# Attention's rows reloaded inside the experts' block, weights behind them, unread products in the last batch, slots by scalar compares

**Trace summary.** How to read it: one execution, slowest core, us unless ns; L and a number is a source line. 1 busy time by engine, 2 the same in 40 slices (tenths; PEclk the granted TensorE clock), 3 DMA queues, 4 the chain that set the end, 5 groups by cost and what they waited for, 6 DMA issues and landing times. The chain is left out here.

```text
span 1139.5 us, 21145 instructions
## 1 busy us (share of the span) xinstructions
PE 955.2 (84%) x7856; PEld 701.3 (62%) x7856; DVE 648.3 (57%) x1256; ACT 457.0 (40%) x801; POOL 189.4 (17%) x270
## 2 busy tenths in 40 slices
PE   2069889959999985999995689989988657999997
PEld 2069757624444444999995345555555445999996
DVE  6999477689999955444431644444444255333331
ACT  1046345568888841333332133333333321333331
POOL 3600000000000001222223122221222101222221
PEclk9999989979999996999998899999999966999999
DMA  2000230001120192011111930000000071111110
GB/s 53 0 1 0 73 158 1 0 1 38 37 74 37 57 387 94 29 38 35 33 34 43 409 142 1 2 0 0 0 0 1 1 288 33 35 34 39 39 28 1
DMA packets 18657, 64.76 MB, mean 57 GB/s; under 512 B 5949, under 2 KB 10175, under 8 KB 13600
## 3 DMA queue, kind: packets, MB, share of 16 engines
q1 hardware_dynamic: 12720, 48.09, 11.0%
q0 software_dynamic: 4512, 10.46, 3.3%
q10 hardware_dynamic: 1360, 5.34, 1.2%
HBM read 55.39 MB, written 10.45 MB: 58 GB/s over the span
## 5 line engine op out<-in xcount | busy, mean ns | idle before, releaser
L1517 ACT ACTIVATE moe1c_hid<-moe1c_h_ps,moe1c_wa 128x128 f32<-128x128 f32 x192 | 54.9, 368 | 139.4 <-PE moe1c_h_ps L1608 139.4
L1517 ACT ACTIVATE moe0c_hid<-moe0c_h_ps,moe0c_wa 128x128 f32<-128x128 f32 x184 | 52.6, 368 | 124.4 <-PE moe0c_h_ps L1608 124.4
L1608 PEld LDWEIGHTS moe1c_h_ps<-moe1c_xt,moe1c_wa 128*128 128x128 f32 x768 | 91.7, 196 | 2.9 <-issue 1.8
L546 PE MATMUL s4b_prod<-s4b_vd,s4b_cw 128*64 128x64 f32 x1024 | 60.3, 225 | 39.4 <-DVE s4b_cw L510 39.4
L1608 PE MATMUL moe1c_h_ps<-moe1c_xt,moe1c_wa 128*128 128x128 f32 x768 | 92.1, 279 | 1.2 <-DVE moe1c_xt L1462 1.2
L1854 DVE TENSOR_REDUCE attn_qk<-attn_s_ps 128x4 f32<-128x512 f32 x64 | 58.4, 955 | 59.0 <-PE attn_s_ps L2041 59.0
L1608 PEld LDWEIGHTS moe0c_h_ps<-moe0c_xt,moe0c_wa 128*128 128x128 f32 x736 | 88.2, 197 | 2.9 <-issue 1.8
L1608 PE MATMUL moe0c_h_ps<-moe0c_xt,moe0c_wa 128*128 128x128 f32 x736 | 88.6, 280 | 1.2 <-DVE moe0c_xt L1462 1.2
L1622 PE MATMUL moe1c_y_ps<-tower_w_all,moe1c_hid 128*128 x384 | 86.7, 379 | 0.0
L546 PEld LDWEIGHTS s4b_prod<-s4b_vd,s4b_cw 128*64 128x64 f32 x1024 | 60.1, 141 | 39.8 <-issue 39.8
L1622 PE MATMUL moe0c_y_ps<-room,moe0c_hid 128*128 x368 | 83.1, 379 | 0.0
(11 more groups left out here) (454 smaller groups left out, 1752.9 us busy)
## 6 DMA issues: line engine op xcount, KB each, us to landing
tower_w_all<-f_w SPq DMA_DIRECT2D x9, 1028.0 KB, 17.4
tower_w_all<-f_w SPq DMA_DIRECT2D x9, 1024.0 KB, 22.6
big<-f_w SPq DMA_DIRECT2D x8, 1028.0 KB, 12.9
room<-f_w SPq DMA_DIRECT2D x8, 1024.0 KB, 4.7
rows<-tower_h ACTq DMA_DIRECT2D x2, 2080.0 KB, 9.7
big<-a_neg SPq DMA_DIRECT2D x1, 4096.0 KB, 17.9
tower_h<-h_mid SPq DMA_DIRECT2D x1, 1792.0 KB, 10.8
moe_b_all<-f_b SPq DMA_DIRECT2D x1, 1152.0 KB, 6.8
```

The costliest lines, as they stand in the source:

```text
L546: last = nc.tensor.matmul(prod[hf][rows, g, :], cw[:, hf, k, g, :], vd[:, hf, m, g].rearrange("p k a -> p (k a)"), start=k == 0, stop=k == 3)
L1517: nc.scalar.activation(hid[:, par, m], h_ps[par][:, m], gelu, bias=wa[:, par, DC * FF + m:DC * FF + m + 1]).then_inc(hid_ready, 1)
L1608: last = mm(h_ps[par][:, m], wa[:, par, c * FF + m * P:c * FF + (m + 1) * P], xt[:, par, c], start=c == 0, stop=c == DC - 1)
```

**Starting point.**

| | us |
|---|---|
| median of 3 runs | 1142.42 (1140.16 to 1145.21) |
| profiled execution, its own time | 1141.33 |
| its span | 1139.5 |
| PE busy | 955.2 (84%) |
| DVE busy | 648.3 (57%) |
| ACT busy | 457.0 (40%) |
| POOL busy | 189.4 (17%) |

**Computes.**

```python
def _L0_ffn_ref(x, switch_w, switch_b, w1, b1, w2, b2):        # first experts' layer, E = 8, F = 1024
    t = x.reshape(-1, d)
    route_prob = jax.nn.softmax(t @ switch_w + switch_b, axis=-1)
    route_prob_max = jnp.max(route_prob, axis=-1)
    routes = jnp.argmax(route_prob, axis=-1)
    for e in range(n_experts):
        y = jax.nn.gelu(t @ w1[e] + b1[e]) @ w2[e] + b2[e]
        out = jnp.where((routes == e)[:, None], y, out)
    out = out * route_prob_max[:, None]
...
def _L1_attn_ref(x, Wq, Wk, Wv, Wo):                            # 16 heads of 16, causal
    q, k, v = proj(Wq), proj(Wk), proj(Wv)
    q, k = _rope(q, pos, inv_freq), _rope(k, pos, inv_freq)
    scores = jnp.einsum('bhqd,bhkd->bhqk', q, k) / jnp.sqrt(d_k)
    scores = jnp.where(causal_mask, -jnp.inf, scores)
    out = jnp.einsum('bhqk,bhkd->bhqd', jax.nn.softmax(scores, axis=-1), v)
    return jnp.einsum('bsi,oi->bso', out, Wo)
...
h = _L0_tok_ref(..., x, 256)                                    # 8 x 256 tokens of 256
h = h + _L0_attn_ref(_layernorm(h), ...)                        # gated layer
h = h + _L0_ffn_ref(_layernorm(h), ...)                         # experts, one of 8 for each token
h = h + _L1_attn_ref(_layernorm(h), ...)                        # attention
h = h + _L1_ffn_ref(_layernorm(h), ...)                         # experts with capacity 256, second choice, shared fallback
```

**Patch.** SyncE issues the reload of `h` inside the block of the first experts' layer, as soon as the last scatters are done; attention's block starts the next layer's weights only when `h` and attention's own tables have landed. The clearing of `qk` moves from GpSimd to the front of VectorE's program. In the last batch of attention and in its finish, TensorE gets products that nobody reads. In both experts' layers, the table that marks each token's slot is built by 16 `tensor_scalar` compares of 128 elements a row, with a scalar in float32 per partition, instead of 4 `tensor_tensor` compares of 512; the computation of `owner` stands behind that of `from_row` and `to_row` instead of ahead of it.

```diff
--- before.py
+++ after.py
@@ -1128,7 +1128,7 @@
 
 
 def experts(nc, h_all, ident, tables, stage, rw, rb, router_loaded, capacity, groups, w1, w2, b2, gelu,
-            rows, result, y, y_stored, spent, w1_early=None, w2_early=None):
+            rows, result, y, y_stored, spent, w1_early=None, w2_early=None, reload=None):
 
 
 
@@ -1174,6 +1174,7 @@
             dest = sb("dest", [P, NT], I32)
             part_i = sb("part_i", [P, 2, NT], I32)
             part = sb("part", [P, 2, NT], BF16)
+            low_f = sb("low_f", [P, NT])
             slot_h = sb("slot_h", [P, NT, P], BF16)
             block_h = sb("block_h", [P, NT, NBLK], BF16)
             ids = sb("ids", [P, NT, 2, NBLK], BF16)
@@ -1232,6 +1233,12 @@
                     sp.dma_start(w2_all[:, e].rearrange("p m d -> p (m d)"), w2[e]).then_inc(w2_loaded, 16)
                 for done_with in spent:
                     sp.sem_clear(done_with)
+                if reload is not None:
+                    sp.wait_ge(rows_stored, 16)
+                    for par in range(2):
+                        sp.wait_ge(y_stored[par], 16 * ((NBLK + 1 - par) // 2))
+                    for loads, ts in zip(*reload):
+                        sp.dma_start(h[:, ts], result.rearrange("(t p) d -> p t d", p=P)[:, ts]).then_inc(loads, 16)
 
             @block.gpsimd
             def _(pool):
@@ -1414,23 +1421,16 @@
                 v.tensor_scalar(part_i[:, 0], dest[:], P - 1, None, op0=ALU.bitwise_and).then_inc(chain, one())
                 v.tensor_scalar(part_i[:, 1], dest[:], 7, None, op0=ALU.arith_shift_right).then_inc(chain, one())
                 settled()
+                v.tensor_copy(low_f[:], part_i[:, 0]).then_inc(chain, one())
                 v.tensor_copy(part[:], part_i[:]).then_inc(parted, 1)
+                settled()
                 dve.wait_ge(parted, 1)
                 v.tensor_tensor(block_h[:], spread(block_no[:, 0:NBLK], 1, NT), spread(part[:, 1], 2, NBLK),
                                 ALU.is_equal).then_inc(chain, one())
                 settled()
                 v.tensor_tensor(ids[:], spread(block_h[:], 2, 2), spread(place[:], 3, NBLK), ALU.mult).then_inc(ids_ready, 1)
-                for c in range(4):
-                    ts = slice(4 * c, 4 * c + 4)
-                    v.tensor_tensor(slot_h[:, ts], spread(slot_no[:], 1, 4), spread(part[:, 0, ts], 2, P),
-                                    ALU.is_equal).then_inc(slots_ready, 1)
-                v.tensor_scalar(own_f[:], block_no[:, 0:NBLK], float(P), None, op0=ALU.mult).then_inc(chain, one())
-                settled()
-                v.tensor_tensor(own[:], spread(own_f[:], 2, G - 1), spread(begin[:, 1:G], 1, NBLK), ALU.is_ge).then_inc(chain, one())
-                settled()
-                v.tensor_reduce(own_f[:], own[:], AX.X, ALU.add).then_inc(chain, one())
-                settled()
-                v.tensor_copy(owner[:], own_f[:]).then_inc(owner_ready, 1)
+                for t in range(NT):
+                    v.tensor_scalar(slot_h[:, t], slot_no[:], low_f[:, t:t + 1], None, op0=ALU.is_equal).then_inc(slots_ready, 1)
                 dve.wait_ge(ids_done, 1)
                 v.tensor_copy(lane_f[:], ids_ps[:, NBLK:2 * NBLK]).then_inc(chain, one())
                 settled()
@@ -1440,6 +1440,13 @@
                 settled()
                 v.scalar_tensor_tensor(to_row[:], lane_f[:], 1.0 / NT, row_f[:], op0=ALU.mult, op1=ALU.add).then_inc(chain, one())
                 settled()
+                v.tensor_scalar(own_f[:], block_no[:, 0:NBLK], float(P), None, op0=ALU.mult).then_inc(chain, one())
+                settled()
+                v.tensor_tensor(own[:], spread(own_f[:], 2, G - 1), spread(begin[:, 1:G], 1, NBLK), ALU.is_ge).then_inc(chain, one())
+                settled()
+                v.tensor_reduce(own_f[:], own[:], AX.X, ALU.add).then_inc(chain, one())
+                settled()
+                v.tensor_copy(owner[:], own_f[:]).then_inc(owner_ready, 1)
                 dve.wait_ge(owner_ready, 1)
                 dve.wait_ge(w1_loaded, 16 * G)
 
@@ -1583,7 +1590,7 @@
                 pe.wait_ge(ids_ready, 1)
                 for t in range(NT):
                     if t % 4 == 0:
-                        pe.wait_ge(slots_ready, t // 4 + 1)
+                        pe.wait_ge(slots_ready, t + 4)
                     last = mm(ids_ps[:, 0:2 * NBLK], slot_h[:, t], ids[:, t].rearrange("p k b -> p (k b)"),
                               start=t == 0, stop=t == NT - 1)
                 last.then_inc(ids_done, 1)
@@ -1623,7 +1630,6 @@
                                   w2_all[:, bass.ds(e, 1), m].rearrange("p e d -> p (e d)"), start=m == 0, stop=m == FC - 1)
                     last.then_inc(y_done, 1)
 
-                pe.wait_ge(ids_ready, 1)
                 for _ in range(10):
                     mm(l_ps[:].rearrange("p q n -> p (q n)"), ones_h[:], slot_h[:, 0:4].rearrange("p t n -> p (t n)"),
                        start=True, stop=True, skip_group_check=True)
@@ -1639,7 +1645,7 @@
                     down(j)
 
 
-def attention(nc, h, ident, ident_h, w_qkv, w_o, rope, stored_rows, y_stored, stored,
+def attention(nc, h, ident, ident_h, w_qkv, w_o, rope, h_loaded, PARTS,
               next_w1, next_w1_all, next_w1_loaded, next_w2, next_w2_all, next_w2_loaded):
 
 
@@ -1654,8 +1660,6 @@
         sb, ps, sem = memory(nc, ctx, "attn")
         six, (s_sum, s_diff, s_var, s_root, mean, rstd), var_ready, root_ready = stats_tables(nc, ctx, "attn")
         stats_made = sem("stats_made")
-        PARTS = (slice(0, TPB), slice(TPB, NT))
-        h_loaded = [sem(f"h_loaded{i}") for i in range(2)]
         wqkv = sb("wqkv", [P, DC, 3 * DM])
         wo = sb("wo", [P, DC, DM])
         table = sb("table", [P, 2, TPB, DK])
@@ -1716,10 +1720,9 @@
 
             @block.sync
             def _(sp):
-                for par in range(2):
-                    sp.wait_ge(y_stored[par], 16 * stored[par])
-                for loads, ts in zip(h_loaded, PARTS):
-                    sp.dma_start(h[:, ts], stored_rows.rearrange("(t p) d -> p t d", p=P)[:, ts]).then_inc(loads, 16)
+                for loads in h_loaded:
+                    sp.wait_ge(loads, 16)
+                sp.wait_ge(loaded, 48)
                 for e in range(NE + 1):
                     sp.dma_start(next_w1_all[:, e], next_w1[e]).then_inc(next_w1_loaded, 16)
                 for e in range(LATER):
@@ -1732,8 +1735,8 @@
                 pool.sem_inc(hidden, 2)
                 one, total = counting()
                 g.memset(v, 0.0).then_inc(made, one())
-                g.memset(qk[:], 0.0).then_inc(made, one())
                 g.memset(mask[:], 0.0).then_inc(made, one())
+                one()
                 pool.wait_ge(made, total())
 
                 g.affine_select(out=mask[:], in_=mask[:], compare_op=ALU.is_ge, fill=-1e30, base=0,
@@ -1820,6 +1823,7 @@
                     vv.tensor_tensor(rstd[:, s], rstd[:, s], s_sum[:, s], ALU.mult).then_inc(stats_made, one())
                     settled()
 
+                vv.memset(qk[:], 0.0).then_inc(made, 1)
                 block_stats(0)
                 variance(0)
                 scale(0)
@@ -2111,6 +2115,8 @@
                             weigh(b - 1, 1 - par, HG - 1)
                         if not last:
                             piece(b + 1, 1 - par, 2 * a)
+                        else:
+                            idle_products(f_ps[:], 4)
                         if a == 2 and not first:
                             project(b - 1, 0)
                         turn_max(b, par, a)
@@ -2126,6 +2132,10 @@
                             piece(b + 1, 1 - par, 2 * a + 1)
                         if a == 2 and not first:
                             project(b - 1, 1)
+                        if last and a == 1:
+                            idle_products(f_ps[:], 4)
+                        elif last and a == 2:
+                            idle_products(f_ps[:], 2)
                         if a in (0, 3):
                             pe.wait_ge(h_done, upto(b - 1) if a else upto(b - 2))
                             idle_products(o_ps[:], 3 if a else 1)
@@ -2136,9 +2146,13 @@
                     turn_back(b, a)
 
                 def finish(b):
+                    idle_products(f_ps[:], 3)
                     weigh(b, 1, HG - 1)
+                    idle_products(f_ps[:], 3)
                     turn_back(b, HG - 1)
+                    idle_products(f_ps[:], 3)
                     turn_output(b)
+                    idle_products(f_ps[:], 3)
                     for k in range(TPB):
                         project(b, k)
 
@@ -2179,16 +2193,18 @@
         w1_all, w1_loaded = big[:].rearrange("p (e n) -> p e n", e=NE), ctx.enter_context(nc.semaphore("w1_early0"))
         gated_layer(nc, h, ident, ident_h, w_in, gamma, beta, d_param, w_out, a_neg, room[:].rearrange("p e t k i -> p (e t) k i"),
```

(6 more changed lines are left out.)

**Forecast.** The prediction took TensorE and VectorE to take turns on the path, each waiting for the other. Gains of 2.5 + 2 + 2.6 = 7.1 us gave a forecast of 1135.3 us, range 1130 to 1141.

**After the run.** New time over old: 0.9929, so faster.

The changed kernel takes 1134.03 us (median of 6 runs, 1132.21 to 1135.75) against 1142.51 us for the kernel before, measured beside it: a ratio of 0.9929, 95% interval 0.9914 to 0.9943. It is faster by 0.7%. The span of the profiled execution fell from 1139.5 to 1130.4 us.

What follows compares the result with a forecast made beforehand.

Steps and rivals of the forecast that it cites:

- the three places: Start of attention, attention's last batch, and the slots in both experts' layers, all on the path.
- the three terms: Gains of 2.5 us at attention's start, 2 us in its last batch, 2.6 us for slots in both layers.
- Last batch: End of attention: full clock saves 1.5 us on eight output products, about as much on transposes and first products; counted 2 us.
- the chance that the clock falls all the same: Attention's last batch: the granted clock may fall despite the unread products, so only 2 us were counted.
- The 0.7: Attention's last batch: unread products fit mostly into waits and cost some 0.7 us.
- Slots and owner: Both experts' layers: short compares save 0.7 us with the extra copy, moving owner another 0.6; 2.6 us for both layers.
- The owner move: Experts' layers: computing owner behind the row numbers saves 0.6 us a layer.
- Start of attention: From attention's block to rotation: rotation starts at 635 to 636 instead of 638.20; gain 2.5 us, up to 4.
- the landing of the tables: Start of attention: with the reload earlier and weights last, the small tables land about 627 us.
- The clearing: Start of attention: zeroing 4096 elements a row on VectorE takes some 4.8 us, so statistics start near 626.5 instead of 624.83.
- the normalised rows: Start of attention: they come near 631 us instead of 631.63, and the second batch of statistics no longer waits for data.

**Why the prediction held, and where its steps missed.**

The prediction was 1135.3 us, in a range of 1130 to 1141, and the time was 1134.03. The direction and the three places were right; the sizes of the three terms were not, and their misses cancel in part: that the total came within 1.3 us of the forecast is partly luck.

**Main cause.** About half of the gain, 4.49 of the 9.12 us by which the span fell, comes from products whose results nobody reads, put into the waits of attention's last batch and its finish. They keep TensorE's granted clock at 2.4 GHz. Before, the clock showed 0.62 and 0.50 from 910 to 920 us, so it had dropped to 1.2 GHz, after a stretch (905 to 910 us) in which TensorE was busy 2.63 of 5 us; with the products it is 1.00 in every window from 895 to 920 us, with TensorE busy 3.8 to 4.9 of every 5 us. The eight output products fell from 3.78 to 1.99 us, and the next layer's first eight transposes from 1.94 to 1.06. With these products as the only change the kernel took 1136.48 us against 1142.53, ratio 0.9956 (0.9940 to 0.9973), and the stretch from the exponential of the last batch's second step to the reciprocal of the square root in the next layer shrank by 4.49 us, exactly as in the changed kernel.

Which of the products matter is shown by single traces. In the three kernels with the products in the finish this stretch took 33.14, 33.14 and 32.84 us, the last without any in the steps; in the five without them it took 37.63, 37.61, 37.58, 40.69 and 39.36, the last with products in the steps. The finish's are what counts. The steps' own products did not pay for themselves where the clock was full anyway: from the second to the last exponential the batch took 14.82 us with them, and 14.34 in the two kernels without them whose clock was full there.

**Last batch, forecast 2 us.** The mechanism was right, the size was not: 4.5 us in the trace, 5.0 us by the ratio of the times. The forecast counted about 3 us of full clock less 0.7 of cost, and was then cut to 2 for the chance that the clock falls all the same. It did not fall. The 0.7 came from no row; the one part of that cost which a trace shows is the 0.5 us of the steps' products. Of the 4.49 us, 0.62 lie in the last batch's steps (15.44 to 14.82 us from its second to its last exponential), 2.20 in the finish (11.88 to 9.68, up to the next block) and 1.67 in the next layer up to the reciprocal (10.31 to 8.64): the forecast had looked at the finish and the first products behind it, which alone gave 3.87.

**Slots and owner, forecast 2.6 us for two layers.** Nearly the right sum from the wrong parts. The prediction took a compare of 128 elements at 0.1 us, from no row. The compares start 0.16 us apart, and one lasts 0.25. Sixteen take 2.68 us, the four of 512 took 2.49, and with the extra copy each layer lost 0.33 us up to the row numbers; with the compares as the only change the kernel took 1142.57 us against 1142.53. The Trainium skill, VectorE: DVE Perf Modes, section on the TRN2 errata, says that operations reading SBUF pay a fixed cost per instruction and advises tiling to 512 elements or more. The trace agrees that a part of the price goes by the instruction: shortly ahead of the compares two instructions of 16 elements, of which neither waits for the other, start 0.08 us apart, and the compares of 128 start 0.16 apart, twice as much for eight times the elements. Per element the sixteen cost 1.3 ns and the four 1.2, so the new form won nothing there.

**The owner move, forecast 0.6 us a layer.** From the tokens' places in the sorted order to the first normalised rows it is worth 1.05 and 1.09 us in the two layers, and alone it gave a ratio of 0.9968 (0.9956 to 0.9980), 3.6 us. The prediction saw the half microsecond that the move takes from the path ahead of the row numbers (0.49 and 0.54 in the trace). It did not see that the move also pushes VectorE's first weight copy behind the first gather. In the eight traces a gather takes 1.41 to 1.82 us where the copy starts within 0.45 us behind it (20 gathers), and 0.94 to 1.23 otherwise; where the copy starts only 0.67 to 0.93 us behind it (six gathers), it takes 0.95. With the copy held back and `owner` left in its old place, the first gather took 1.02 us instead of 1.62 and its rows landed 0.5 us sooner, while a later gather, now beside the copy, took 1.72. By the Trainium skill, SBUF — State Buffer, section on its two separate sides, GpSimd cannot write the descriptors of its transfers while VectorE runs a copy that uses both ports; the traces agree with that, as the slow gather follows the copy wherever it is put, and each of the 20 slow gathers ends 0.11 to 0.14 us behind the end of the copy.

Behind that, the first two blocks' products got the full clock back sooner: in the first experts' layer TensorE's clock was at 1.2 GHz there for about 6.8 us in the kernel before and 3.4 in the changed one and in the one with the owner move alone, summed over windows of 1 us. The time there from the first normalised rows to the third block's transposes was 7.7 to 8.1 us in the six kernels without the move and 6.6 and 6.8 in the two with it. Why the clock came back sooner no run separates. In the second layer the same stretch varied between 5.2 and 7.8 us among kernels without the move, so its part there is not settled.

**Start of attention, forecast 2.5 us.** Against the kernel before it gave 1.4 us in the changed kernel and 1.1 alone. The stretch itself varies: from attention's block to rotation it was 15.96 to 17.42 us in the five kernels with the old start, and 14.66 and 14.99 in these two. The time with this part as the only change (ratio 0.9990, 0.9973 to 1.0006) can't tell it from nothing. The step that failed is the landing of the tables at about 627 us, put at 5 us behind the block; TensorE started at 628.48, 7.76 us behind the block, when the rotation table had landed. The tables were rid of the 13 weight transfers, but not of the 1.8 MB of rows in the reload's second part. With that part of the rows issued behind the tables TensorE started 6.13 us behind the block, held by the clearing instead. The clearing itself was put too long, 4.8 us from the pace of the slot compares; it took 3.47. And the normalised rows were not what was waited for, in either trace: they were ready at 632.4 and 629.4, but TensorE's eight unread products held its first transposes until 634.8 and 631.9. In the changed kernel these products, 3.59 us long behind the landing of the tables, stood on the path for 2.5 us. Rotation then waited 1.42 us for TensorE.

**What stays open.** The four parts alone multiply to 0.9917, against 0.9929 together, which agrees within the intervals. The middle of attention, from the first rotation to the last batch's second exponential, has the same code in all. It took 252.4 us in three of the traces (the kernel before, the changed one and the one with the products alone) and 254.1 to 255.6 in the other five. Among the five are the two that touch nothing in attention, with only the compares or only the owner move, so this has no relation to what was changed; a single trace's span is therefore not evidence for a microsecond elsewhere, and only the stretches are.

**What to carry to other kernels.**

Where a pipeline drains, look at the granted clock from there into the next stage: a few unread products in the waits of the finish returned 4.5 us here by doubling the speed of what stood behind them, while those in the steps ahead of it won nothing. When work is moved off a chain on one engine, look also at what moves with it, since a VectorE copy that starts just behind a GpSimd gather cost the gather 0.5 to 0.8 us here. A part of the price of compares of 128 elements goes by the instruction: price them from a row of about the same size, not from a guess at the element rate.

**What the runs showed of the hardware.**

GpSimd's gather of 128 rows took 0.94 to 1.23 us alone and 1.41 to 1.82 us where a VectorE copy of 128x2056 float32 (1.23 us) started 0.06 to 0.45 us behind it; it then ended 0.11 to 0.14 us behind the copy. Where the copy started 0.67 us or more behind it, it took 0.95. VectorE cleared 128x4096 float32 in 3.47 us, close to GpSimd's 3.51 for the same. The rotation table's 32 KB took 8.1 us to land beside the weights and the rows, 6.5 beside 1.8 MB of rows, and 4.1 with neither, behind 1 MB of attention's own weights. After a layer's last scatter GpSimd stood idle for 4.23 us before it began attention's block, with or without the reload in front.
